# Attention scores of the first eight units in two pairs of heads

## What was changed

For units below 8 the scores of heads 0 and 1 are made first, after a wait for the exponentials of heads 0 and 1 of the unit before, and then those of heads 2 and 3, after a wait for that unit's other two. Within a pair, the matmuls of two heads alternate instead of those of four. The semaphore of the scores counts two a unit, and VectorE's first half waits for the first pair alone in these units. All other units keep one pass over four heads.

```diff
             def load_keys(b, g):
-                sp.wait_ge(score_mm, G * (TPB * b - 1) + g + 1)
+                sp.wait_ge(score_mm, 2 * (G * (TPB * b - 1) + g + 1))
...
-                wait(pe, exp_done, J * u)
-                for rt in range(RT):
-                    cols = slice(rt * P, (rt + 1) * P)
-                    for n, (q, part) in enumerate(((q_hi, 0), (q_lo, 0), (q_hi, 1))):
-                        for j in range(J):
-                            feats = slice(j * DH, (j + 1) * DH)
-                            last = nc.tensor.matmul(s_bank[:, j, cols], q[feats, cols], keys[feats, part, g, :],
-                                                    start=n == 0, stop=n == 2)
-                last.then_inc(score_mm, 1)
+                pairs = ((0, 1), (2, 3)) if u < OUT else ((0, 1, 2, 3),)
+                for heads in pairs:
+                    wait(pe, exp_done, J * (u - 1) + heads[-1] + 1)
+                    for rt in range(RT):
+                        cols = slice(rt * P, (rt + 1) * P)
+                        for n, (q, part) in enumerate(((q_hi, 0), (q_lo, 0), (q_hi, 1))):
+                            for j in heads:
+                                feats = slice(j * DH, (j + 1) * DH)
+                                last = nc.tensor.matmul(s_bank[:, j, cols], q[feats, cols], keys[feats, part, g, :],
+                                                        start=n == 0, stop=n == 2)
+                    last.then_inc(score_mm, 2 // len(pairs))
...
-                wait(act, score_mm, u)
+                wait(act, score_mm, 2 * u)
...
+                dve.wait_ge(score_mm, 2 * u + half + 1 if u < OUT else 2 * u + 2)
                 if half == 0:
-                    dve.wait_ge(score_mm, u + 1)
```

## The computation

```python
q = _split_heads(hidden_states @ w_q, HEADS)
k = _split_heads(text @ w_k, HEADS)
v = _split_heads(text @ w_v, HEADS)
out_text = _merge_heads(_sdpa(q, k, v))
mask_ip = _ip_mask(bbox, B, S, hidden_states.dtype)
out_ip = _merge_heads(_sdpa(q, k_ip, v_ip, mask=mask_ip))
out = out_text + IP_SCALE * out_ip
out = out @ w_out + b_out
out = out + residual
```

## The kernel as it stood

| | |
|---|---|
| median of 3 runs | 881.4 us (878.78 to 881.92) |
| profiled execution, its own time | 878.04 us |
| its span | 875.7 us |
| TensorE matmuls busy | 846.7 us (97%) |
| VectorE busy | 667.3 us (76%) |
| ScalarE busy | 619.0 us (71%) |
| mean granted TensorE clock | 0.988 |

### Profiler output for the unedited kernel

The page is one execution under the profiler, slowest core; times in us unless marked ns, Lnnn a source line. Parts: engine busy times, 40 slices in busy tenths (PEclk is TensorE's granted clock), DMA queues, the critical chain, the costliest instruction groups (busy, mean ns, idle before and its releaser), DMA issues.

```text
span 875.7 us, 25421 instructions
## 1 busy us (share of the span) xinstructions
PE 846.7 (97%) x9274; PEld 662.4 (76%) x9274; DVE 667.3 (76%) x1057; ACT 619.0 (71%) x2929; POOL 458.7 (52%) x412
## 2 busy tenths in 40 slices
PE   7999878999999999999999999999999999999997
PEld 6798656777777777777777777777777777777775
DVE  4575768878888888778878888887788788888862
ACT  5426767778777767776787777777767877776740
POOL 5303654655565566556555655665565556556430
PEclk9999978999999999999999999999999999999999
DMA  9793794777887788777877787777787778777675
GB/s 322 256 323 85 166 233 108 194 198 190 204 219 195 193 197 204 202 182 193 208 207 190 206 205 207 182 193 197 203 207 185 203 188 207 178 204 170 161 190 176
DMA packets 83667, 173.74 MB, mean 198 GB/s; under 512 B 17272, under 2 KB 25688, under 8 KB 83288
## 3 DMA queue, kind: packets, MB, share of 16 engines
q1 hardware_dynamic: 83544, 172.14, 75.3%
HBM read 62.63 MB, written 24.90 MB: 100 GB/s over the span
## 4 chain that ended last, share of the span: by engine, by line
PE 86%; ACT 5%; DVE 4%; DMA 3%; SPq 2%; issue 1%; ACTq 0%; DVEq 0%
PE s_bank L502 13%; PE q_bank L476 11%; PE q_bank L477 10%; PE q_bank L478 10%; PE o_bank L534 9%; PE o_bank L535 9%; PE o_bank L536 9%; PE pv_bank L518 9%; ACT probs L671 4%; SPq L333 2%; DMA by_key<-blocks 1%; DVE top L811 1%; DMA x_raw<-xT 1%; DVE wo_lo L800 1%; DVE wq_lo L777 1%
## 5 line engine op out<-in xcount | busy, mean ns | idle before, releaser
L671 ACT ACTIVATE probs<-s_bank,top 128x120 f32<-128x120 f32 x1280 | 445.8, 402 | 178.0 <-DVE ip_s L813 178.0
L671 ACT ACTIVATION_READ_ACCUMULATOR probs<-s_bank,top 128x1 f32 x1280 | 317.4, 248 | 0.0
L906 POOL TENSOR_TENSOR probs<-probs,shares 128x960 f32<-128x960 f32 x160 | 285.3, 1805 | 0.0
L912 POOL TENSOR_TENSOR x_lo<-x_raw,x_hi 128x512 fp32r<-128x512 f32 x75 | 95.8, 1286 | 261.4 <-ACT x_hi L658 261.4
L837 DVE STREAM_TRANSPOSE blocks<-probs 128x1024 f32<-128x1024 f32 x160 | 197.6, 1235 | 7.2 <-POOL probs L906 7.0
L811 DVE TENSOR_REDUCE top<-s_bank 128x8 f32<-128x960 f32 x160 | 184.2, 1151 | 9.8 <-PE s_bank L502 3.0
L476 PE MATMUL q_bank<-x_lo,wq_hi 128*128 128x512 f32 x400 | 169.2, 423 | 0.0
L477 PE MATMUL q_bank<-x_hi,wq_lo 128*128 128x512 f32 x400 | 160.5, 401 | 0.0
L478 PE MATMUL q_bank<-x_hi,wq_hi 128*128 128x512 f32 x400 | 160.1, 400 | 0.0
L502 PEld LDWEIGHTS s_bank<-keys,q_hi 32*128 32x128 f32 x2560 | 107.3, 188 | 40.8 <-issue 40.8
L502 PE MATMUL s_bank<-keys,q_hi 32*128 32x128 f32 x2560 | 126.5, 278 | 7.9 <-ACT probs L671 7.9
(11 more groups left out here) (118 smaller groups left out, 1255.2 us busy)
## 6 DMA issues: line engine op xcount, KB each, us to landing
by_key<-blocks SPq DMA_DIRECT2D x640, 128.0 KB, 2.5
x_raw<-xT SPq DMA_DIRECT2D x76, 256.0 KB, 3.3
residual<-xT SPq DMA_DIRECT2D x75, 256.0 KB, 3.6
outT<-out_sb SPq DMA_DIRECT2D x75, 256.0 KB, 3.4
raw<-wk SPq DMA_DIRECT2D x8, 320.0 KB, 4.8
raw<-wv SPq DMA_DIRECT2D x8, 320.0 KB, 6.4
raw<-wkip SPq DMA_DIRECT2D x8, 320.0 KB, 3.5
raw<-wvip SPq DMA_DIRECT2D x8, 320.0 KB, 8.4
```

Of the source, the lines that this page charges most:

```text
L671: last = nc.scalar.activation(probs[:, u % 2, j, rt, 0:TEXT], s_bank[:, j, at:at + TEXT], ACT.Exp, bias=top[:, u % 2, j, rt:rt + 1], accum ...
L906: nc.gpsimd.tensor_tensor(part, part, shares[:, slot, 0, 8 * half:8 * half + 8].unsqueeze(2).to_broadcast([P, 8, TEXT]), ALU.mult).then_in ...
L912: nc.gpsimd.tensor_tensor(x_lo[:, c % XRING, :], x_raw[:, c % 2, :], x_hi[:, c % XRING, :].bitcast(F32), ALU.subtract).then_inc(x_lo_done, 1)
```

## Forecast, written ahead of the run

Only the first eight units could change, where TensorE waits 7.9 us for exponentials; a gain of about 1.6 us, nearly spent on average against a possibly slower pitch, gave 881.0 us, between 876.5 and 885.3 us.

## Timing with the edit

Change in run time: +0.25%.

The changed kernel took 882.61 us (median of 20 runs, 878.43 to 884.32), the kernel before 879.25 us on the same chips (20 runs, 877.41 to 882.38). The ratio is 1.0025 with a 95% interval of 1.0014 to 1.0035: slower by 0.25%, about 2.2 us. The profiled execution of the changed kernel had a span of 881.1 us, against 875.7 us before. Single executions of either kernel lie up to 6 us apart, so the 5.4 us between these two spans are not the size of the effect.

A forecast was written before the change was run, and what follows sets the result against it.

The forecast's parts named there:

- the 0.5% that was held likeliest: Whole kernel: practically no change, within 0.5%, chance 0.67; faster by over 0.5% had 0.18, slower by over 0.5% had 0.15.
- The pitch: First eight units' scores: whether two heads at a time take as long as four; both about equally likely, something between possible.
- two heads at the old pitch: Scores of the first eight units: half of a unit's 48 matmuls takes 0.78 us, half of 1.56 us.
- two heads at double the pitch: Scores of the first eight units: two heads take as long as four, so each unit costs 1.56 us more.
- nearly spent on average: First eight units: the gain of about 1.6 us set against the pitch, leaving practically no change, 881.0 us.
- the full doubling: Strongest way to the slower side: three units at 1.56 us less 0.8 us of waits, 3.9 us more, 885.3 us.
- A gain of 1.6 us: Early start: about 0.4 us each in units 1, 2, 4 and 5, nothing in units 6 and 7.
- TensorE's 0.8 us of waits: Units 0 to 3: only 0.8 us of TensorE waits, 0.41 before unit 1 and 0.39 before unit 2, absorb longer scores.
- the 7.9 us: First eight units: TensorE waits 7.9 us in all for the last exponentials of the unit before.
- 0.4 us in each of units 1, 2, 4 and 5: Units 1 and 2 give back about their 0.4 us waits; units 4 and 5 an estimated 0.4 us each, half of 0.78.
- VectorE come to the next maximum behind the reciprocals: Early units: VectorE reaches the next maximum only behind the previous unit's reciprocals, which need all its exponentials, limiting ScalarE's 2.36 us idle.
- TensorE fill the time in units 1 and 2: Units 1 and 2: TensorE itself then fills the time, so each gives back only about its 0.4 us wait.

## Afterwards

### Why the prediction was wrong

The main cause of the measured loss is that a pass of scores over two heads takes as long as a pass over four, 1.56 us each. A unit's scores so took 2.5 us instead of 1.56. With the two passes kept and the early start taken out, the kernel took 889.28 us against 880.57 us (ratio 1.0094), about 8.3 us slower. The early start then gave back about 6 us, which leaves the 2.2 us by which the changed kernel was slower (ratio 1.0025, 1.0014 to 1.0035). The forecast was 881.0 us, 0.4 us below the 881.4 us known then. The time rose instead, so the direction was wrong, although the measured 882.61 us lies within the range of 876.5 to 885.3 us and within the 0.5% that was held likeliest. Point by point:

- **The pitch.** This is the step that failed. The forecast gave equal odds to two heads at the old pitch and two heads at double the pitch, and called the gain "nearly spent on average". The trace of the changed kernel decides it: a pass over two heads takes 1.56 us, exactly what a pass over four heads took. Two directly successive passes overlap at their seam, so a unit's scores cost 2.5 us, 0.95 us more, and not the 1.56 us more of the full doubling.
- **The weighing.** The average doesn't follow from the forecast's own two cases. A gain of 1.6 us and a loss of 3.9 us at equal odds make a loss of about 1.2 us, 882.6 us, and not a gain of 0.4. So the forecast's own terms pointed to a slower kernel. That this average falls on the measured time is luck: the kernel before took 879.25 us beside the changed one and not 881.4, and the price lay between the two cases.
- **What the waits absorb.** In the case of full doubling the forecast charged three units and let TensorE's 0.8 us of waits ahead of units 1 and 2 take up some of it. The form of that sum was about right. With two heads at a time in units 0 to 3 alone, TensorE didn't wait ahead of units 1 and 2 any more, the time from the scores before to theirs grew by 0.5 us each and not by 0.95, and the first four units took 2.50 us longer in the trace; three units at 0.95 us less 0.8 us would be 2.05. But it is the early start that makes these waits usable. TensorE waits for exponentials that themselves wait for its scores: with the early start taken out, the wait ahead of unit 1 stayed at 0.39 us (0.41 before) and the time from unit 0's scores to unit 1's grew by 0.94 us, the whole of the longer scores. Of the 7.9 us that the forecast read as waits of the first eight units, 0.39 stand ahead of unit 8 in the trace.
- **What the early start gives.** The forecast counted 1.6 us, 0.4 us in each of units 1, 2, 4 and 5. For units 1 and 2 that is about what the traces show: 0.46 us ahead of unit 1 (10.11 us from unit 0's scores without the early start, 9.65 with it), and with half of the products left out 0.43 us ahead of unit 2. In all it gave about 6 us beside full scores (1.0094 to 1.0025) and about 2.7 us with half of the products left out (0.9953 to 0.9923, with intervals that just overlap). In the one trace of the kernel without the early start the granted clock fell to 0.83 between units 1 and 2, which accounts for about 1.2 us of the 6; the runs don't show where the rest beyond the counted gain arises. The forecast had VectorE come to the next maximum behind the reciprocals and TensorE fill the time in units 1 and 2. The order was right, but VectorE then waited another 0.42 us for the longer first pass; TensorE did fill the time, 9.66 us between those two units' scores instead of 9.16.
- **Where it shows.** The 2.50 us of units 0 to 3 stand in stretches at the full clock and repeat from trace to trace. By the times, two heads at a time in units 0 to 3 alone gave 1.0014 (1.0000 to 1.0027), in units 4 to 7 alone 1.0005 (0.9987 to 1.0022), and with only unit 7 put back to one pass 1.0020 (1.0001 to 1.0039). So the loss that is shown stands in units 0 to 3; none is shown in units 4 to 7, and a small one isn't excluded. In the profiled execution unit 7's scores took 4.84 us at the low clock, which looks like the culprit; the last of these runs doesn't bear that out as the main loss.

### What to carry to other kernels

Splitting a packed group of small matmuls so that a part can start early can make each part as long as the whole, as here, where half of the matmuls, on half of the row groups, took the same 1.56 us: price the split from the pass's length, not from its share of the matmuls. And a wait is slack only if what ends it doesn't depend on the work that is to fill it; in this loop of scores, maxima and exponentials, 0.95 us added to the scores came out as 0.94 us from unit to unit at the full clock, and as about 0.5 us once an early start let the wait be used. When a forecast rests on two cases, work out their average in numbers. An early start and its price should be measured apart, since here 8.3 us of loss and 6 us of gain looked like almost nothing.

### What the runs showed of the hardware

The seam between two passes on different row groups is partly free: two passes of 1.56 us took 2.50 us back to back, and 1.56 us each with a wait of 0.47 us between. TensorE's clock also differed from stretch to stretch. The windows of the changed kernel (stretch, length, TensorE's busy time and matmuls, granted clock, DMA share, GB/s) show it around unit 7, and the last line is unit 7's first score matmuls on TensorE's timeline:

```profile
130.00:140.00 10.00, 7.64 (x71) 0.83 0.74 186
140.00:150.00 10.00, 8.26 (x56) 0.60 0.56 127
150.00:160.00 10.00, 10.00 (x108) 0.88 0.27 61
...
141.74 0.33 PE L506 MATMUL s_bank<-keys,q_hi 32*128 32x128 f32 x2 [4.10 <-DVE q_lo L847]
```

A mean of 0.60 is mostly the lower level, 1.2 GHz, with some time at 2.4 GHz. TensorE had stood idle for 4.10 us just before, waiting for `q_lo`, and the two passes of unit 7 then took 4.84 us instead of 2.50. In the kernel before, a comparable wait of 3.48 us stood ahead of unit 7's scores, which then took 1.96 us instead of 1.56. The runs here don't show how much of the 2.2 us such clock changes carry; the 2.50 us of units 0 to 3 stand at a granted clock of 1.00.
